# A state-space sum kept open in two PSUM banks, its C products moved to GpSimd and VectorE

### What does this kernel compute?

```python
def step(state, xs):
    d_t, B_t, C_t, u_t = xs
    dA = jnp.exp(d_t[..., None] * A)
    state = state * dA + (d_t * u_t)[..., None] * B_t[:, None, :]
    y_t = jnp.einsum('ben,bn->be', state, C_t)
    return (state, y_t)
...
y = y + D[None, :, None] * u
y = y * jax.nn.silu(z)
```

### What was edited?

The 16 C rows are sent to all partitions beside the B rows (scratch and broadcast grow from 512 to 768 columns). After the scans of a half state, its 256 own positions of two chunks (128x512 elements) are multiplied in place by the C row: 20 of the 32 half states on GpSimd, 12 on VectorE. TensorE then transposes them with accumulation into two PSUM banks that stay open from the term D * u (now a product with a diagonal matrix that GpSimd builds) to the last state, and the gate reads these banks. The gathers, the two skip multiplications, the transposed C columns and acc's own buffer go. The constant products between the pieces now add zeros to an open bank. The attention's output shares the ring of the three decay banks, so some of its pieces move by one to three slots. The second norm's negated mean and its product go, and its normalisation subtracts the mean directly.

```diff
-WARM_FIRST, WARM_STATE, WARM_PROBS, WARM_VALUES, WARM_TURN, WARM_OUT = 12, 2, 2, 1, 2, 3
+WARM_FIRST, WARM_STATE, WARM_PROBS, WARM_VALUES, WARM_TURN, WARM_OUT = 12, (2, 1), 2, 1, 2, 3
 WARM_QUANT = 45
 FIRST_SIGN, SIGN_EVERY = 2, 2
 SIGNS_GATE = 14
 DVE_INPUTS = [(0, 0), (0, 1)]
+PART = [(n, i) for n in range(DS) for i in range(2)]
+POOL_OUTPUTS = [(n, i) for n, i in PART if i == 0 or n % 4 == 1]
+DVE_OUTPUTS = [m for m in PART if m not in POOL_OUTPUTS]
...
+def sum_slot(n, i):
+    return EC * (n + 1) + 2 * i
+
+
+def out_slot(w):
+    return window_slot(w) + 5
...
+    return out_slot(w) + 2
...
+def ring_uses():
 
     uses = []
-    for s in range(SLOTS):
-        n, at = divmod(s, EC)
-        if n and at == 0:
-            uses += [("state", OT * (n - 1) + i) for i in range(OT)]
-        uses += [("out", w) for w in range(TT) if out_slot(w) == s]
+    for k in range(CHUNKS):
+        uses += [("out", w) for w in range(TT) if out_slot(w) + 2 == k]
+        uses.append(("decay", k))
     return uses
 
 
-TURNS = turn_uses()
-
-
-def decoder_layer(nc, xT_in, x_in, cols_in, bias_in, ident_in, bd_in, d_in, wc_in, wqkv_in, wd_in, ctxT_in, inT_in,
+RING = ring_uses()
...
-        scratch = nc.dram_tensor("b_scratch", (DS, S), F32, kind="Internal").ap()
+        scratch = nc.dram_tensor("bc_scratch", (DS, S + OWN), F32, kind="Internal").ap()
...
-        c_cols = sb("c_cols", [P, OT, DS])
-        b_row = sb("b_row", [P, BROWS, S])
+        bc_row = sb("bc_row", [P, BROWS, S + OWN])
+        b_row, c_row = bc_row[:, :, 0:S], bc_row[:, :, S:S + OWN]
...
-        bank_ccol = bank[7]
-        bank_skip = (bank[7], bank[6])
+        bank_acc = (bank[7], bank[6])
-        bank_turn = (bank[3], bank[7])
-        bank_val = bank[6]
-        spare = bank_val[:, 3 * P:4 * P]
+        bank_val = bank[3]
...
+        def ring_bank(use):
+            return bank_da[RING.index(use) % DA_BANKS]
+
+        def ring_free(engine, use):
+
+            k = RING.index(use) - DA_BANKS
+            if k >= 0:
+                kind, at = RING[k]
+                engine.wait_ge(h_done if kind == "decay" else r1_done, at + 1)
...
+            def outputs(n, i):
+                pool.wait_ge(h_done, EC * n + EH * (i + 1))
+                nc.gpsimd.tensor_tensor(h[:, n % 2, halves(i), OWN:S], h[:, n % 2, halves(i), OWN:S],
+                                        c_row[:, n % BROWS].unsqueeze(1).to_broadcast([P, EH, OWN]), ALU.mult)\
+                    .then_inc(hc_done, 1)
+
+            pool.wait_ge(ident_ld, 16)
+            pool.wait_ge(cols_ld, 16)
+            for c in range(EC):
+                nc.gpsimd.tensor_scalar(diag_d[:, c], ident[:], col("d", c), None, ALU.mult).then_inc(dd_done, 1)
...
                 inputs(n, i)
+                if (n - 1, i) in POOL_OUTPUTS:
+                    outputs(n - 1, i)
...
+            for m in POOL_OUTPUTS:
+                if m[0] == DS - 1:
+                    outputs(*m)
...
+                late = RING[RING.index(("decay", s + DA_BANKS)) - DA_BANKS] != ("decay", s)
+                if not late:
+                    decay(s + DA_BANKS)
...
-                if n >= 2 and c == 0:
-                    dve.wait_ge(state_Td, OT * (n - 1))
-                nc.vector.tensor_tensor_scan(h[:, n % 2, c], bank_da[k % DA_BANKS][:], b_x[:, n % 2, c], 0.0, ALU.mult, ALU.add)\
+                if n >= 2 and c % EH == 0:
+                    dve.wait_ge(sum_mm, PART.index((n - 2, i)) + 1)
+                nc.vector.tensor_tensor_scan(h[:, n % 2, c], ring_bank(("decay", k))[:], b_x[:, n % 2, c], 0.0, ALU.mult, ALU.add)\
                     .then_inc(h_done, 1)
 
-            def gather(n, i):
-
-                dve.wait_ge(state_Td, OT * n + i + 1)
-                if n == 0:
-                    dve.wait_ge(ccol_done, 1)
-                    dve.wait_ge(acc_in, i + 1)
-                else:
-                    dve.wait_ge(gath_done, OT * (n - 1) + i + 1)
-                nc.vector.scalar_tensor_tensor(acc[:, i], state_bank(n, i)[:], c_cols[:, i, n:n + 1], acc[:, i],
-                                               ALU.mult, ALU.add).then_inc(gath_done, 1)
+            def outputs(n, i):
+
+                dve.wait_ge(h_done, EC * n + EH * (i + 1))
+                nc.vector.tensor_tensor(h[:, n % 2, halves(i), OWN:S], h[:, n % 2, halves(i), OWN:S],
+                                        c_row[:, n % BROWS].unsqueeze(1).to_broadcast([P, EH, OWN]), ALU.mult)\
+                    .then_inc(dhc_done, 1)
...
-                    dve.wait_ge(gath_done, OT * (DS - 1) + i + 1)
-                    nc.vector.tensor_tensor(acc[:, i], acc[:, i], zg[:, i], ALU.mult).then_inc(gate_step, 1)
+                    dve.wait_ge(sum_mm, 2 * DS)
+                    nc.vector.tensor_tensor(acc[:, i], bank_acc[i][:], zg[:, i], ALU.mult).then_inc(gate_step, 1)
...
+                for n, i in DVE_OUTPUTS:
+                    if EC * n + EH * (i + 1) == s:
+                        outputs(n, i)
...
             def skip(i, chunks):
                 for c in chunks:
-                    last = tr(bank_skip[i][:, c * P:(c + 1) * P], u[:, c, own_tile(i)], ident[:])
+                    pe.wait_ge(dd_done, c + 1)
+                    last = mm(bank_acc[i][:, c * P:(c + 1) * P], u[:, c, own_tile(i)], diag_d[:, c], start=c == 0, stop=False)
                 if EC - 1 in chunks:
-                    last.then_inc(skip_T, 1)
+                    last.then_inc(skip_mm, 1)
...
             def attention_out(w):
-                turn_free(("out", w))
-                stay_warm(out_bank(w), WARM_OUT)
+                ring_free(pe, ("out", w))
+                stay_warm(ring_bank(("out", w)), WARM_OUT)
                 pe.wait_ge(cT_done, w + 1)
                 if w == 0:
                     pe.wait_ge(wd_ld, 16)
                 for c in range(CC):
-                    last = mm(out_bank(w)[:], cT[:, c], wd[:, c], start=c == 0, stop=c == CC - 1)
+                    last = mm(ring_bank(("out", w))[:], cT[:, c], wd[:, c], start=c == 0, stop=c == CC - 1)
                 last.then_inc(out_mm, 1)
 
-            def state_T(n, i):
-                turn_free(("state", OT * n + i))
-                if i == 0:
-                    stay_warm(state_bank(n, i), WARM_STATE)
-                    pe.wait_ge(h_done, EC * (n + 1))
-                for c in range(EC):
-                    last = tr(state_bank(n, i)[:, c * P:(c + 1) * P], h[:, n % 2, c, own_tile(i)], ident[:])
-                last.then_inc(state_Td, 1)
+            def add_state(n, i):
+                add_zeros(WARM_STATE[i])
+                if (n, i) in POOL_OUTPUTS:
+                    pe.wait_ge(hc_done, POOL_OUTPUTS.index((n, i)) + 1)
+                else:
+                    pe.wait_ge(dhc_done, DVE_OUTPUTS.index((n, i)) + 1)
+                for t in range(OT):
+                    for c in range(EH * i, EH * i + EH):
+                        last = mm(bank_acc[t][:, c * P:(c + 1) * P], h[:, n % 2, c, own_tile(t)], ident[:],
+                                  start=False, stop=(n, c) == (DS - 1, EC - 1))
+                last.then_inc(sum_mm, 1)
...
+            def add_zeros(count):
+
+                for _ in range(count):
+                    mm(bank_acc[0][:, 0:P], zeros[:], ones[:], start=False, stop=False)
...
-                n, at = divmod(s, EC)
-                if n and at == 0:
-                    for i in range(OT):
-                        state_T(n - 1, i)
+                for n, i in PART:
+                    if sum_slot(n, i) == s:
+                        add_state(n, i)
```

More of the change, by code:

```diff
@@ L70 @@
 for _name, _n in (("bc", CC), ("bq", CC), ("bk", CC), ("bv", CC), ("taps", EC * DC), ("conv_b", EC), ("dt_b", EC),
-                  ("a_log", EC * DS), ("flag", 1), ("parity", 2)):
+                  ("a_log", EC * DS), ("d", EC), ("flag", 1), ("parity", 2)):
     COLS[_name] = slice(_at, _at + _n)
@@ L143, in decoder_layer @@
         ones = sb("ones", [P, P])
+        zeros = sb("zeros", [P, P])
         neg_half = sb("neg_half", [P, OT])
@@ L164, in decoder_layer @@
         probs = sb("probs", [P, 2, HG, P])
+        diag_d = probs[:, 0]
         pT = sb("pT", [P, 2, HG, P])
@@ L194, in decoder_layer @@
         soft, relu = b_x[:, 0], b_x[:, 1]
-        acc = sb("acc", [P, OT, DI])
         zg = b_x[:, 0].rearrange("p c l -> p (c l)")[:, 0:OT * DI].rearrange("p (t e) -> p t e", t=OT)
+        acc = b_x[:, 0].rearrange("p c l -> p (c l)")[:, OT * DI:2 * OT * DI].rearrange("p (t e) -> p t e", t=OT)
         x2 = h[:, 0].rearrange("p c l -> p (c l)")[:, 0:OT * H].rearrange("p (t e) -> p t e", t=OT)
@@ L212, in decoder_layer @@
         mv2 = sb("mv2", [P, OT, 2])
-        small = {k: sb(k, [P, OT]) for k in ("ve2", "neg_mean2", "rs2", "nm2", "veq", "rsq", "am", "q_rec", "q_mul",
+        small = {k: sb(k, [P, OT]) for k in ("ve2", "rs2", "veq", "rsq", "am", "q_rec", "q_mul",
                                             "q_inv", "q_out", "ve3", "rs3")}
@@ L254, in decoder_layer @@
```

(120 more changed lines are left out.)

21 lines of the change are left out of this document (2 added, 19 removed).

### What does the profiler show before the change?

How to read it: one execution, slowest core, us unless ns; L and a number is a source line. 1 busy time by engine, 2 the same in 40 slices (tenths; PEclk the granted TensorE clock), 3 DMA queues, 4 the chain that set the end, 5 groups by cost and what they waited for, 6 DMA issues and landing times.

```text
span 213.6 us, 3075 instructions; the slowest of 8 cores (209.3 to 213.6 us)
## 1 busy us (share of the span) xinstructions
PE 180.4 (84%) x1100; PEld 134.1 (63%) x1100; DVE 169.5 (79%) x241; ACT 130.5 (61%) x256; POOL 84.0 (39%) x54
## 2 busy tenths in 40 slices
PE   7699998999699959897798959894738998999970
PEld 7342443488588837796587848793437997766620
DVE  0059379998979796997889889999999975684654
ACT  2035597468959584894869857896379911843310
POOL 1000000029999975575647747586800030000001
PEclk9999999999969997999699999999975799999998
DMA  7898369961121262610510625009005000000002
GB/s 151 250 275 289 130 85 294 319 287 52 49 52 48 74 222 38 210 49 29 220 49 2 209 92 196 0 9 368 18 0 196 3 0 2 0 3 0 0 0 98
DMA packets 6270, 23.34 MB, mean 109 GB/s; under 512 B 848, under 2 KB 1232, under 8 KB 4464
## 3 DMA queue, kind: packets, MB, share of 16 engines
q1 hardware_dynamic: 5792, 21.98, 31.9%
q10 hardware_dynamic: 464, 1.18, 2.2%
HBM read 22.60 MB, written 0.56 MB: 108 GB/s over the span
## 4 chain that ended last, share of the span: by engine, by line
PE 55%; DVE 21%; issue 12%; ACT 6%; DMA 3%; POOLq 0%; DVEq 0%; POOL 0%
PE bank L1121 11%; DVE h L695 9%; PE bank L1100 7%; PE bank L1112 6%; DVE acc L706 5%; PE bank L924 5%; ACT probs L497 4%; PE bank L928 3%; DMA ctx_delta<-inT_dram 3%; DVE neg_max L713 3%; PE bank L1056 3%; PE bank L1027 3%; PE bank L1003 3%; PE bank L999 2%; PE bank L1065 2%
## 5 line engine op out<-in xcount | busy, mean ns | idle before, releaser
L373 POOL TENSOR_TENSOR b_x<-u,b_row 128x1024 f32<-128x1024 f32 x30 | 72.6, 2426 | 69.9 <-DVE u L669 45.7
L695 DVE TENSOR_TENSOR_SCAN h<-bank,b_x 128x512 f32<-128x512 f32 x64 | 75.1, 1206 | 0.6 <-ACT bank L489 0.5
L1121 PE MATMUL bank<-ones 128*128 128x128 f32 x326 | 52.9, 303 | 8.5 <-DVE acc L706 7.3
L489 ACT ACTIVATE bank<-ctx_delta,a_neg 128x512 f32<-128x512 f32 x64 | 44.4, 697 | 20.5 <-DVE h L695 19.8
L1121 PEld LDWEIGHTS bank<-ones 128*128 128x128 f32 x326 | 45.4, 209 | 15.4 <-DVE acc L706 9.6
L706 DVE SCALAR_TENSOR_TENSOR acc<-bank,c_cols,acc 128x512 f32<-128x512 f32 x32 | 23.4, 730 | 0.7 <-PE bank L1065 0.6
L1065 PE MATMUL bank<-ident,h 128*128 128x128 f32 x128 | 19.6, 302 | 2.9 <-DVE h L695 2.9
L1013 PE MATMUL bank<-ident,probs 128*128 128x128 f32 x64 | 10.3, 284 | 11.8 <-ACT probs L497 11.8
L497 ACT ACTIVATE probs<-bank,neg_max 128x128 f32<-128x128 f32 x64 | 18.5, 387 | 1.7 <-DVE neg_max L713 1.7
L1065 PEld LDWEIGHTS bank<-ident,h 128*128 128x128 f32 x128 | 16.6, 157 | 3.8 <-DVE h L695 3.5
L1013 PEld LDWEIGHTS bank<-ident,probs 128*128 128x128 f32 x64 | 6.9, 141 | 14.4 <-ACT probs L497 14.4
(11 more groups left out here) (122 smaller groups left out, 253.7 us busy)
## 6 DMA issues: line engine op xcount, KB each, us to landing
w_raw<-w_dram SPq DMA_DIRECT2D x6, 1024.0 KB, 6.8
b_row<-b_scratch SPq DMA_DIRECT2D x16, 256.0 KB, 3.7
d_a<-w_dram SPq DMA_DIRECT2D x4, 1024.0 KB, 11.8
xT_k<-xT_dram SPq DMA_DIRECT2D x1, 1024.0 KB, 12.2
x<-x_dram SPq DMA_DIRECT2D x1, 1024.0 KB, 18.3
xT_k<-w_dram SPq DMA_DIRECT2D x1, 1024.0 KB, 7.2
ctx_delta<-w_dram SPq DMA_DIRECT2D x1, 1024.0 KB, 4.7
wqkv<-wqkv_dram SPq DMA_DIRECT2D x1, 768.0 KB, 14.0
```

What stands on the lines that cost most here:

```text
L373: nc.gpsimd.tensor_tensor(b_x[:, n % 2, halves(i)], u[:, halves(i)], b_row[:, n % BROWS].unsqueeze(1).to_broadcast([P, EH, S]), ALU.mult)\
L489: nc.scalar.activation(bank_da[k % DA_BANKS][:], delta[:, c], ACT.Exp, scale=a_neg[:, c, n:n + 1])\
L695: nc.vector.tensor_tensor_scan(h[:, n % 2, c], bank_da[k % DA_BANKS][:], b_x[:, n % 2, c], 0.0, ALU.mult, ALU.add)\
L1121: mm(to[:, 0:P], ones[:], ones[:], start=True, stop=True)
```

### How long did it take before?

| | us |
|---|---|
| time, median of 2 runs | 223.39 (219.71 to 227.06) |
| profiled execution, its own time | 215.46 |
| its span, slowest core | 213.6 (all cores 209.3 to 213.6) |
| PE busy | 180.4 (84%) |
| DVE busy | 169.5 (79%) |
| ACT busy | 130.5 (61%) |
| POOL busy | 84.0 (39%) |
| mean granted clock of TensorE, the two dies | 0.939 and 0.934 |

### What happened to the run time?

Change in run time: +15.5%.

The changed kernel took 250.75 us (median of 11 runs, 248.49 to 254.24) where the kernel before took 219.46 us (10 runs beside it, 215.54 to 229.81). The ratio is 1.1554, with a 95% interval of 1.1483 to 1.1624: 15.5% slower, about 34 us, where 212 us and a gain were forecast.

The account below looks back on a forecast made before the run. VectorE was taken to bound the kernel before the gate; its work alone put the gate near 150 us, GpSimd's load at 153 or 154, 6 us of waits near 159, 8 us earlier: 212 us, range 204 to 221.

Parts of the forecast that it names:

- I put 6 us on all this: Before the gate: GpSimd's pauses and waits of TensorE and the decays add 6 us, putting the gate near 159 us.
- What bounds the stretch: From the first state's second-half multiplication (46.7 us) to the gate (167.4 us), 120.7 us, VectorE bounds the kernel.
- What VectorE loses: VectorE loses 32 gathers of 0.73 us, 23.3 us, and two skip multiplications ahead of 46.7 us, about 1.4 us.
- What VectorE gains: Before the gate, VectorE gains 12 half-size multiplications of about 0.62 us each, 7.4 us.
- GpSimd's load: Inputs, bias additions, small roots and 20 products take GpSimd 105 us from 45.4 us; gate not before 153 or 154 us.
- The strongest way to the other side: All GpSimd work stretches by a fifth, 105 to 126 us, kernel about 228 us; slower by over 2% had chance 0.13.
- TensorE's sums: TensorE takes the sums in program order between attention's pieces; some waits expected, within the 6 us for all pauses.
- The gain that was forecast, 8 us: Gate near 159 us, 8 us earlier, the rest unchanged but for one small product less; faster by over 2% 0.65.

### Why was the prediction wrong?

**The main cause of the measured outcome, 15.5% slower, is one late factor.** The C products put waits for scans into GpSimd's program order ahead of the inverse root of attention's layer norm. ScalarE, also in order, stood 23.2 us in four waits for that root (before: none), with decays and softmax exponentials behind it. With the root moved ahead of those products, one line, the changed kernel fell from 250.75 to 219.89 us, from 1.155 to 1.006 of the kernel before. With the root alone made late in the old kernel, that took 240.6 us, 1.089 of itself. The step of the prediction that failed is "I put 6 us on all this", its term for every wait: the sum priced GpSimd's load and VectorE's, named waits of TensorE and of the decays, and never followed what GpSimd's other small operations feed. In place of 6 us VectorE's stretch to the gate (the product that closes the state-space block) held 38 us more idle time than before. The diff showed it: the product for state n-1 is queued behind the input for state n, and waits for four scans more than that input, while the condition that places the root behind attention's residual was left as it was (the residual itself moved two slots later).

**What bounds the stretch: right for the kernel before, and no longer true of the changed one.** That VectorE sets the time between the first inputs and the gate fits the old kernel: it stood 0.5 us before scans, 0.7 us before gathers and 9.8 us in all of 120.7 us. The whole difference did lie in that stretch, 154.5 us in place of 120.7 us, with 46.2 us from the gate to the end in both. But VectorE now stood idle for 48.1 us of it, so pricing its work alone could not give the time.

**What VectorE loses: right.** 32 gathers (PSUM bank times a column of C, added to the sum) of 0.73 us went, 23.4 us.

**What VectorE gains, 7.4 us for 12 products: too small by half or more.** They took 15.8 us in the changed kernel and 19.7 us with the root early, 1.3 and 1.6 us each in place of 0.62 us. The shortest took 0.67 and 0.69 us; the rest is waiting. Cut to two elements per partition in the kernel with the root early they still took 15.6 us, one of them 4.07 us, and ten of the twelve ended within 0.02 us of the end of one of GpSimd's operations. The Trainium skill, "SBUF — State Buffer", section "Who interferes with whom", says that a VectorE instruction with two SBUF inputs contends with a GpSimd instruction that reads SBUF, since its second input comes through a read interface that the two share, and calls the contention an exclusive lock. The traces agree: the products (two SBUF inputs) took up to 4.07 us, and the scans (a PSUM and an SBUF input) took 1.21 us in every kernel here, whatever GpSimd did.

**GpSimd's load: right in its size, and not the limit.** 30 inputs, 20 products and four bias additions came to 73.1 us, 25.3 us and 5.1 us, close to the forecast (71.7, 25.2 and 5.0 us). It was not what ended the stretch: GpSimd itself stood 42.0 us for scans in front of its products.

**The strongest way to the other side: the right row, the wrong victim.** The prediction read two inputs that took 5.76 us beside a multiplication of VectorE as a sign that all of GpSimd's work would stretch by a fifth. GpSimd's operations nearly kept their length (2.45 us for an input, before 2.43 us; 1.27 us for a product, in the mean); nearly all of the waiting was VectorE's. The 228 us that I gave it were passed, by another mechanism, so it is luck that this paragraph of the prediction had the direction right.

**TensorE's sums: left out.** The prediction named waits for them and no cost. As products with the identity they took 256 records where the transposes took 128, 39.8 us in place of 19.6 us. It hardly matters: with transposes put back the changed kernel went from 1.155 to 1.137 of the kernel before (the intervals overlap), and with the root early they changed nothing (1.006 and 1.011).

**The gain that was forecast, 8 us, isn't there even with the root early.** VectorE's ledger from the second input multiplication to the gate, in us: gathers with their waits 24.1 to 0, products 0 to 19.7, idle before the scans 0.5 to 5.6, before the row maxima 1.7 to 3.6, the gate's wait for the last sum 0 to 2.7, idle before attention's residual 2.8 to 1.0, before the softmax reciprocals 3.5 to 0.5; together +0.5 us, measured +2.7 us (120.7 to 123.4 us; most of the rest is the overlap that goes with 21 instructions fewer). So some 12 us went to the products' waits for GpSimd, and about 5 us net to waits for decays, scores and the last sum. With all products cut to two elements per partition the ratio was 0.967, so their work and its waits cost at least about 4% (the small products still took 7.8 us on VectorE). How much of the remaining idle time comes from attention's output sharing the ring of the decay banks (ScalarE waited 8.9 us for it with the root early) and how much from attention's own chain wasn't tried.

### What carries over to other kernels?

When operations that wait for late data are put into an engine's queue, look at every small operation behind them and at who needs its result: an engine at 45% load can stop the three others. Two tests are cheap: move the small operation ahead, or make it late alone in the old kernel. And work taken from a VectorE operation with a PSUM input and given to one with two SBUF inputs is to be priced with GpSimd's running operation added, as long as GpSimd is busy beside it.

### What did the runs show of the hardware?

- The time of a VectorE multiplication of two SBUF operands holds its wait for GpSimd, and shows as busy time with no idle time before it. With 2 elements per partition it took 0.14 us at the least and 4.07 us at the most: this one outlasted the end of one operation of GpSimd and ended with the next, 0.02 us after it. Why it didn't come in between the two isn't known. It can't be seen in a view of waits; the spread of lengths of one form shows it (0.69 to 2.86 us for 128x512 with the root early).
- It goes both ways: GpSimd's first input multiplication, beside one of VectorE with two SBUF inputs, took 3.37 us in place of 2.36 us.
- A matrix product of fp32 with the identity, 128x128, left two records in the trace, where a transpose of the same tile left one (256 and 128 for the same sums, 306 and 302 ns in the mean).
- After 6 us with 0.2 us of work TensorE ran the next 9 us, wholly busy, at a mean granted clock of 0.53; four transposes took 1.12 us in place of 0.60 us.
